# Grouped attention: the last head turned by pairs of groups into the score banks, one eviction on VectorE, the first half projected in the loop

## The diff under test

Head 5's eviction of PTb moves from ScalarE to VectorE, which does both of that head. The last head is transposed by pairs of groups, each pair into one score bank (Sb[0], Sb[1]); VectorE evicts the first pair and ScalarE the second, and the sums of the last head are taken by pairs. Each mask and each exponential now has its own count on its semaphore. The scales of the first half are transposed, evicted and applied inside the loop, and the first half of the output product stands between the two pairs of the last transposes; the scales are evicted by VectorE. The output goes to the second half of Ob instead of to Sb[1].

```diff
--- before.py
+++ after.py
@@ -54,6 +54,7 @@
 REP = 4
 BIG = 3.0e38
 NPR = 3
+TURNED_BY_DVE = (5,)
 F = 1024
 FC = F // P
 C_MLP = LAYERS * NCOL
@@ -216,6 +217,7 @@
         gq_done, gq_hi, gq_lo = sem("gq_done"), sem("gq_hi"), sem("gq_lo")
         g_scored, g_masked, g_exp, g_turned = sem("g_scored"), sem("g_masked"), sem("g_exp"), sem("g_turned")
         gpt_out, g_pv, g_rsum = sems("gpt_out", TC), sem("g_pv"), sem("g_rsum")
+        last_turned, last_out = sem("last_turned"), sems("last_out", 2)
         scale_spread, scale_turned, scale_out = sem("scale_spread"), sem("scale_turned"), sem("scale_out")
         og_ready, last_done = sem("og_ready"), sem("last_done")
         centered, shifted, stored = sem("centered"), sem("shifted"), sem("stored")
@@ -260,6 +262,14 @@
             if k % 2 == 0:
                 return Sb[half]
             return (Kb, Vb)[half][:, :, :].rearrange("p a b -> p (a b)")
+
+        def scale_place(a):
+
+            return Vb[:, 0, 0:Q] if a else Ob[:, Q:2 * Q]
+
+        def last_places(half):
+
+            return gPT[(KVH - 1) % 2].rearrange("p t (g q) -> p t g q", g=GR)[:, :, 2 * half:2 * half + 2, :]
 
         def grouped_turned(t):
 
@@ -623,13 +633,11 @@
             for k in range(4):
                 grouped_query_hi(k)
 
-            def grouped_exps(k):
-                for g in range(GR):
-
-                    act.wait_ge(g_masked, 2 * k + g // 2 + 1)
-                    ins = act.activation(gprob[k % NPR][:, g, :], gprob[k % NPR][:, g, :], ACT.Exp, scale=-1.0,
-                                         bias=gnmax[:, k, g:g + 1], accum_out=gsum[:, k, g:g + 1])
-                ins.then_inc(g_exp, 1)
+            def grouped_exp(k, g):
+                act.wait_ge(g_masked, GR * k + g + 1)
+                p = gprob[k % NPR][:, g, :]
+                act.activation(p, p, ACT.Exp, scale=-1.0, bias=gnmax[:, k, g:g + 1],
+                               accum_out=gsum[:, k, g:g + 1]).then_inc(g_exp, 1)
 
             def grouped_out(k):
 
@@ -640,16 +648,19 @@
                 act.activation(gPT[k % 2][:, 0, :].rearrange("p (g q) -> p g q", q=Q), grouped_turned(0),
                                ACT.Copy).then_inc(gpt_out[0], 1)
 
-            for k in range(KVH + 1):
-                if k < KVH:
-                    grouped_exps(k)
+            for k in range(KVH):
+                for g in range(GR):
+                    grouped_exp(k, g)
                 if k == 0:
                     for j in range(4, KVH):
                         grouped_query_hi(j)
-                if k:
+                if k and k - 1 not in TURNED_BY_DVE:
                     grouped_out(k - 1)
-            act.wait_ge(scale_turned, 1)
-            act.activation(out_scale, Sb[0][:, 0:NA * Q].rearrange("p (a q) -> p a q", a=NA), ACT.Copy).then_inc(scale_out, 1)
+
+            act.wait_ge(last_turned, 2)
+            act.wait_ge(g_pv, KVH - 2)
+            act.activation(last_places(1), Sb[1][:, :].rearrange("p (t g q) -> p t g q", t=TC, g=2),
+                           ACT.Copy).then_inc(last_out[1], 1)
 
 
         @block.vector
@@ -829,33 +840,36 @@
                 for half in range(2):
                     dve.wait_ge(g_scored, 2 * k + half + 1)
                     if k >= NPR:
-                        dve.wait_ge(g_turned, 2 * (k - NPR) + 2)
+                        dve.wait_ge(g_turned, TC * (k - NPR + 1))
                     for g in range(2 * half, 2 * half + 2):
-                        ins = dve.tensor_tensor_reduce(
+                        dve.tensor_tensor_reduce(
                             out=gprob[k % NPR][:, g, :], in0=grouped_scores(k, half)[:, g % 2 * S:(g % 2 + 1) * S],
                             in1=mask[:, :], scale=-1.0, scalar=BIG, op0=ALU.add, op1=ALU.min,
-                            accum_out=gnmax[:, k, g:g + 1])
-                    ins.then_inc(g_masked, 1)
-
-            def grouped_out(k):
-                dve.wait_ge(g_turned, TC * k + 2)
+                            accum_out=gnmax[:, k, g:g + 1]).then_inc(g_masked, 1)
+
+            def grouped_out(k, t):
+                dve.wait_ge(g_turned, TC * k + t + 1)
 
                 if k >= 2:
                     dve.wait_ge(g_pv, k - 1)
-                dve.tensor_copy(gPT[k % 2][:, 1, :].rearrange("p (g q) -> p g q", q=Q),
-                                grouped_turned(1)).then_inc(gpt_out[1], 1)
+                dve.tensor_copy(gPT[k % 2][:, t, :].rearrange("p (g q) -> p g q", q=Q),
+                                grouped_turned(t)).then_inc(gpt_out[t], 1)
 
             def grouped_reciprocals(a):
 
-                dve.wait_ge(g_exp, (a + 1) * K4)
+                dve.wait_ge(g_exp, GR * (a + 1) * K4)
                 dve.reciprocal(grsum[:, a * K4:(a + 1) * K4, :], gsum[:, a * K4:(a + 1) * K4, :]).then_inc(g_rsum, 1)
 
             def grouped_scaled(a):
 
                 dve.wait_ge(g_pv, (a + 1) * K4)
-                dve.wait_ge(scale_out, 1)
+                dve.wait_ge(scale_out, a + 1)
                 dve.tensor_tensor(Og[:, a, :], grouped_sum_bank(a)[:, 0:Q], out_scale[:, a, :],
                                   ALU.mult).then_inc(og_ready, 1)
+
+            def scales_out(a):
+                dve.wait_ge(scale_turned, a + 1)
+                dve.tensor_copy(out_scale[:, a, :], scale_place(a)).then_inc(scale_out, 1)
 
             mask_and_max(0)
             for k in range(2, 4):
@@ -869,13 +883,22 @@
                         grouped_query_lo(j)
                 if k == K4:
                     grouped_reciprocals(0)
-                if k == KVH - 1:
-                    grouped_reciprocals(1)
-                grouped_out(k)
-            for a in range(NA):
-                grouped_scaled(a)
+                if k == KVH - 2:
+                    scales_out(0)
+                    grouped_scaled(0)
+                if k < KVH - 1:
+                    if k in TURNED_BY_DVE:
+                        grouped_out(k, 0)
+                    grouped_out(k, 1)
+
+            grouped_reciprocals(1)
+            dve.wait_ge(last_turned, 1)
+            dve.wait_ge(g_pv, KVH - 2)
+            dve.tensor_copy(last_places(0), Sb[0][:, :].rearrange("p (t g q) -> p t g q", t=TC, g=2)).then_inc(last_out[0], 1)
+            scales_out(1)
+            grouped_scaled(1)
             dve.wait_ge(last_done, 1)
-            add_residual(4, Sb[1][:, 0:D])
+            add_residual(4, Ob[:, D:2 * D])
             moments(3)
             dve.wait_ge(var_ready, 4)
             dve.scalar_tensor_tensor(out=y, in0=x[:, :], scalar=mv[:, 0:1], in1=rows[:, R_GAMMA:R_GAMMA + D],
@@ -1118,7 +1141,7 @@
             def grouped_score(k):
 
                 if k >= 2:
-                    pe.wait_ge(g_masked, 2 * (k - 1))
+                    pe.wait_ge(g_masked, GR * (k - 1))
                 pe.wait_ge(kp_ready, k + 1)
                 pe.wait_ge(gq_lo, k + 1)
                 for half in range(2):
@@ -1135,7 +1158,7 @@
                 grouped_query(k)
 
             def grouped_turn(k):
-                pe.wait_ge(g_exp, k + 1)
+                pe.wait_ge(g_exp, GR * (k + 1))
                 for t in range(TC):
 
                     if k:
@@ -1144,6 +1167,31 @@
                         ins = pe.transpose(grouped_turned(t)[:, g, :], gprob[k % NPR][:, g, t * P:(t + 1) * P],
                                            ident)
                     ins.then_inc(g_turned, 1)
+
+            def last_turn(half):
+
+                k = KVH - 1
+                for g in range(2):
+                    pe.wait_ge(g_exp, GR * k + 2 * half + g + 1)
+                    for t in range(TC):
+                        out = Sb[half][:, (t * 2 + g) * Q:(t * 2 + g + 1) * Q]
+                        ins = pe.transpose(out, gprob[k % NPR][:, 2 * half + g, t * P:(t + 1) * P], ident)
+                ins.then_inc(last_turned, 1)
+
+            def last_sums(half):
+
+                pe.wait_ge(last_out[half], 1)
+                k = KVH - 1
+                for t in range(TC):
+                    for g in range(2 * half, 2 * half + 2):
+                        ins = pe.matmul(grouped_sum_bank(1)[g * VC:(g + 1) * VC, 0:Q], Vz[t][:, k * VC:(k + 1) * VC],
+                                        gPT[k % 2][:, t, g * Q:(g + 1) * Q], start=False, stop=(t == TC - 1))
+                return ins
+
+            def turn_scales(a):
+                pe.wait_ge(scale_spread, a + 1)
+                pe.transpose(scale_place(a), scale_rows[:, a, :, :, :].rearrange("p g k d -> p (g k d)"),
+                             ident).then_inc(scale_turned, 1)
 
             def grouped_sums(k):
 
@@ -1159,28 +1207,31 @@
             def grouped_output(a):
 
                 pe.wait_ge(og_ready, a + 1)
-                return pe.matmul(Sb[1][:, 0:D], Og[:, a, :], go_w[:, a, :], start=(a == 0), stop=(a == NA - 1))
+                return pe.matmul(Ob[:, D:2 * D], Og[:, a, :], go_w[:, a, :], start=(a == 0), stop=(a == NA - 1))
 
             for k in range(KVH):
```

(27 more changed lines are left out.)

## The computation

```python
q = q.reshape(b, l, KVH, GROUPS, HD).transpose(0, 2, 3, 1, 4)
k = k.reshape(b, s, KVH, HD).transpose(0, 2, 1, 3)
v = v.reshape(b, s, KVH, HD).transpose(0, 2, 1, 3)
scores = jnp.einsum('bkgld,bksd->bkgls', q, k) * scale
scores = scores + encoder_attention_mask[:, :, None, :, :]
attn = jax.nn.softmax(scores, axis=-1)
out = jnp.einsum('bkgls,bksd->bkgld', attn, v)
out = out.transpose(0, 3, 1, 2, 4).reshape(b, l, H)
out = out @ Wo + bo
x = out + hidden_state
# then a layernorm of x with gamma and beta
```

## Where the time went without the edit

| what | before |
|---|---|
| time, median of 3 runs | 172.85 us (172.61 to 174.04) |
| time of the profiled execution | 173.11 us |
| span of its slowest core (core 4) | 171.3 us |
| spans of cores 0 to 7 | 168.8, 170.3, 167.7, 170.7, 171.3, 170.6, 168.9, 170.4 us |
| mean granted TensorE clock of cores 0 to 7 | 0.979, 0.996, 0.996, 0.983, 0.947, 0.957, 0.996, 0.997 |
| granted clock from 156 to 162 us, core 4 and core 7 | 0.81 and 1.00 |
| TensorE busy in that stretch (6.00 us), core 4 and core 7 | 5.84 and 4.23 us |
| ScalarE busy in that stretch, core 4 and core 7 | 5.30 and 5.19 us |
| busy over the span of core 4: TensorE, VectorE, ScalarE, GpSimd | 88%, 64%, 63%, 45% |

### One profiled run, no edit

The page is one execution under the profiler, slowest core; times in us unless marked ns, Lnnn a source line. Parts: engine busy times, 40 slices in busy tenths (PEclk is TensorE's granted clock), DMA queues, the critical chain, the costliest instruction groups (busy, mean ns, idle before and its releaser), DMA issues.

```text
span 171.3 us, 3541 instructions; the slowest of 8 cores (167.7 to 171.3 us)
## 1 busy us (share of the span) xinstructions
PE 150.1 (88%) x1212; PEld 137.4 (80%) x1212; DVE 110.4 (64%) x308; ACT 107.1 (63%) x294; POOL 76.6 (45%) x78
## 2 busy tenths in 40 slices
PE   0398989999999999999889999999879798899970
PEld 0278989999999988999779998999659596587640
DVE  0246879779779776656877688677250169778442
ACT  2126694696696686263676867765276449999710
POOL 0054093562652858936096569200049896000001
PEclk9999999999999999999999999999999888678885
DMA  4999968999684599505995124694000000000000
GB/s 125 255 280 329 266 234 264 290 312 332 222 289 122 204 279 239 190 0 129 261 336 170 65 85 101 119 275 161 0 0 4 0 2 0 0 6 0 0 4 31
DMA packets 8657, 25.60 MB, mean 149 GB/s; under 512 B 1088, under 2 KB 1344, under 8 KB 8384
## 3 DMA queue, kind: packets, MB, share of 16 engines
q1 hardware_dynamic: 8496, 25.11, 49.1%
q10 hardware_dynamic: 144, 0.28, 0.9%
HBM read 25.25 MB, written 0.13 MB: 148 GB/s over the span
## 4 chain that ended last, share of the span: by engine, by line
PE 55%; ACT 15%; DMA 12%; DVE 9%; issue 4%; POOL 3%; POOLq 0%; SPq 0%; ACTq 0%; DVEq 0%
ACT wqo_ring L630 5%; PE Ob L985 5%; PE Qb L951 4%; DMA wqo_ring<-wo_dram 4%; DMA wkv_ring<-wkv_dram 4%; DMA first<-first_dram 4%; DVE prob L679 3%; PE PTb L974 3%; PE Kb L893 3%; PE Kb L895 3%; PE Kb L894 3%; PE Vb L893 3%; PE Vb L895 2%; PE Vb L894 2%; POOL wkvl L360 2%
## 5 line engine op out<-in xcount | busy, mean ns | idle before, releaser
L360 POOL TENSOR_TENSOR wkvl<-wkv_ring,wkvh 128x1024 fp32r<-128x1024 f32 (+1 forms) x15 | 34.5, 2301 | 40.2 <-ACT wkvh L500 32.8
L538 ACT ACTIVATE prob<-Sb,nmax 128x257 f32<-128x257 f32 x32 | 14.9, 472 | 12.2 <-DVE nmax L671 12.1
L484 ACT ACTIVATE keys_hi<-Kb 128x512 fp32r<-128x512 f32 x16 | 9.6, 599 | 17.7 <-PE Kb L895 14.5
L679 DVE TENSOR_SCALAR prob<-prob,rsum 128x256 f32<-128x256 f32 x32 | 19.7, 656 | 0.6
L893 PE MATMUL Kb<-cTh,wkvl 128*128 128x256 f32 x60 | 17.5, 292 | 1.0 <-POOL wkvl L360 0.9
L985 PE MATMUL Ob<-PT,values 128*128 128x128 f32 x128 | 17.3, 278 | 0.8 <-ACT PT L546 0.8
L893 PE MATMUL Vb<-wkvh,cTl 128*128 128x256 f32 x60 | 17.9, 299 | 0.0
L951 PE MATMUL Qb<-hT,wqo_ring 128*128 128x128 f32 x128 | 16.9, 275 | 0.6 <-ACT hT L551 0.6
L378 POOL TENSOR_TENSOR rstd<-rstd,minus_half 128x1 f32<-128x1 f32 x4 | 3.0, 748 | 31.1 <-DVE rstd L716 31.1
L894 PE MATMUL Kb<-cTl,wkvh 128*128 128x256 f32 x60 | 16.9, 281 | 0.0
L895 PE MATMUL Kb<-cTh,wkvh 128*128 128x256 f32 x60 | 16.9, 281 | 0.0
(11 more groups left out here) (154 smaller groups left out, 430.6 us busy)
## 6 DMA issues: line engine op xcount, KB each, us to landing
wkv_ring<-wkv_dram SPq DMA_DIRECT2D x13, 768.0 KB, 6.7
wqo_ring<-wq_dram SPq DMA_DIRECT2D x16, 256.0 KB, 6.8
wqo_ring<-wo_dram SPq DMA_DIRECT2D x16, 256.0 KB, 6.0
wkv_ring<-w_dram SPq DMA_DIRECT2D x2, 1024.0 KB, 9.8
wkv_ring<-wkv_dram SPq DMA_DIRECT2D x4, 256.0 KB, 7.5
wkv_ring<-wkv_dram SPq DMA_DIRECT2D x2, 512.0 KB, 10.0
rows<-rows_dram SPq DMA_DIRECT2D x1, 832.0 KB, 8.6
gw<-gw_dram SPq DMA_DIRECT2D x1, 640.0 KB, 7.5
```

What stands on the lines that cost most here:

```text
L360: pool.tensor_tensor(wkvl[i][:, part], wkv[J % RAW_KV][:, part], wkvh[i][:, part].bitcast(F32), ALU.subtract).then_inc(wkv_lo, 1)
L538: act.activation(prob[:, h, :], Sb[h][:, 0:T1], ACT.Exp, bias=nmax[:, h:h + 1], accum_out=sums[:, h:h + 1]).then_inc(exp_done, 1)
L679: ins = dve.tensor_scalar(prob[:, h, 0:S], prob[:, h, 0:S], rsum[:, h:h + 1], None, ALU.mult)
```

## A guess before measuring

ScalarE bounds full-clock cores, TensorE the slowest core: about 1.2 us gained on the former, 0 within 0.3 us on core 4, 0.3 to 1.2 us on other late cores; 0.6 us off the median gives 172.25 us, likely 171.5 to 173.1.

## Measured

The edit saved 0.58% of the run time.

The changed kernel takes 172.03 us (median of 20 runs), the kernel before 172.93 us on the same chip (median of 20). The ratio is 0.9942, with a 95% interval of 0.9924 to 0.996: 1.0 us less, the interval being 0.7 to 1.3 us. Slow runs, in which cores of one die are held at a lower clock, are left out of every ratio and stay in the medians.

What follows compares the result with a forecast made beforehand.

Steps and rivals of the forecast that it cites:

- ScalarE's moved eviction: Grouped attention: moving head 5's eviction from ScalarE to VectorE takes about 0.49 us off the path that ScalarE bounds at full clock.
- The last head in other banks: Last head's transposes need not wait for head 6's eviction, the next 0.49 us on the chain; filled gaps give 0.81 us.
- Half of the product leaves the end: Half of the output product, 1.15/2 = 0.57 us, leaves the end, but its work now stands before the last sums.
- some 0.4 us of waits around the scales and the end: At full clock, TensorE's waits around the scales and at the end go too, some 0.4 us.
- The sum for a core with full clock: Filled gaps give back 0.81 us once and waits some 0.4 us: about 1.2 us earlier on such a core.
- The slowest core: Core 4, at a lower TensorE clock, is bound by TensorE itself, so its sum is 0, within 0.3 us.
- VectorE's doubled eviction holding the next transposes: On core 4, VectorE's two evictions of 0.69 us for head 5 may hold the next transposes by 0.1 to 0.3 us.
- The way to the other side: VectorE's doubled eviction and the early half projection hold TensorE, 0.69 us each at core 4: 173.6 us; slower by over 1%, 0.04.

## Looking back

### Why the prediction was right, and where it was off

The forecast was 172.25 us, between 171.5 and 173.1 us, and within 1% of before; measured were 172.03 us and 0.58% less. The mechanism was right: TensorE waited for evictions behind ScalarE's exponentials. That the sum came out this close is partly luck, on a core with full clock and for the slowest core.

**The main cause.** TensorE no longer stands idle for evictions that ScalarE makes late. ScalarE's queue held the exponentials of head k ahead of the eviction of head k-1, and TensorE's transposes of the last two heads (6 and 7, counted from 0) each waited 0.8 us for it. With the last head transposed into the two score banks, which no eviction has to clear first, as the only change, the last eight transposes started at once and the stretch from the first exponential to the residual fell from 24.40 to 23.56 us, 0.84 us. With head 5's eviction on VectorE as the only change it fell by 0.48 us, to 23.92 us. Together they gave 23.08 us; the whole change gives 23.12 us. They account for the whole net gain of 1.28 us on a core with full clock.

**ScalarE's moved eviction, forecast at 0.49 us: right.** Alone it gave 0.48 us, and undone alone it took back 0.48 us. That holds on cores with full clock; more on the others below.

**The last head in other banks, forecast as the eviction it need not wait for and the filled gap of 0.81 us: right.** It gave 0.84 us alone. Taken back from the whole change it is worth only 0.38 us, since the first half of the output product, which now stands in the loop, would fill that same gap.

**Half of the product leaves the end, "1.15/2 = 0.57 us": wrong as a gain.** The prediction did say that this work now stands before the last sums, and left the term out of its sum, but it counted on the waits at the end going and put no cost on the move. With the product put back at the end alone, the stretch fell by another 0.44 us, to 22.68 us. TensorE has no gap left in the loop that the half could fill, and at the end it fills the 0.37 us in which VectorE scales the other half. What the forecast had as "some 0.4 us of waits around the scales and the end" is right for the scales: with both scales at the end the stretch was 0.40 us longer than with them in the loop, at the same place of the product. The two cancel: 0.40 us gained and 0.44 us lost.

**The sum for a core with full clock, 0.81 + 0.4 = about 1.2 us: close to 1.28 us by luck.** It counted one gap of 0.81 us. There were two, and the eviction and the banks together gave 0.48 + 0.84 = 1.32 us, 0.51 us more than it had. It had 0.4 us for the scales and the end, where the scales' 0.40 us less the early product's 0.44 us leave nothing. The two errors nearly cancel.

**The slowest core, forecast to gain nothing: this is why 0.6 us was forecast for the whole kernel where 1.0 us was measured.** The forecast took the core with a clock of 0.81, whose profile had the longest span, for the one that sets the median. Such cores are not what the median hangs on: of the 20 executions after the change, two had a core with a mean clock under 0.96, and they took 173.27 and 174.26 us; in 17 of the others the slowest core had a mean clock of 0.983 to 0.991, and in one 0.974. Of 26 executions of the kernel before on another chip, 25 had no core under 0.975, and took 172.62 to 173.87 us. For a core at 0.81 itself the forecast of no gain may well be right: in the two executions of the kernel before that are on record with a core at such a mean clock, its span was 171.3 and 172.2 us (mean clock 0.947 and 0.946), in the two after 171.4 and 172.4 us (0.945 both). That is no proof, as the start of the last layer differs from run to run and no core showed 0.81 through the tail in any of the seven later profiles. The Trainium skill has on the page "TensorE: Matmul & The Clock Gate", in its Part 1, a limiter that takes a whole die to 13/16 of the clock once three of its cores run dense matmuls; the 0.81 of this trace fits that number (13/16 is 0.8125), but here cores 4 and 5 had it while cores 6 and 7 of the same die stood at 1.00, so the trace doesn't bear out the whole die.

**VectorE's doubled eviction holding the next transposes, forecast at 0.1 to 0.3 us on a core with low clock: it shows on other cores.** On some cores the clock falls from 1.00 to 0.50, from TensorE's 2.4 to its 1.2 GHz level, early in the loop. After the change, core 1, stretches of 2 us (start and end, length, busy time and number of instructions of each engine, then TensorE's clock, the DMA share and GB/s):

```profile
144.00:146.00 2.00, 0.32 (x2) 0.00 (x0) 1.94 (x9) 2.00 (x9) 0.55 (x1) 1.00 0.00 0
146.00:148.00 2.00, 1.69 (x18) 1.36 (x22) 1.97 (x10) 2.00 (x9) 0.00 (x0) 0.74 0.00 0
148.00:150.00 2.00, 2.00 (x17) 1.32 (x9) 1.18 (x4) 2.00 (x10) 0.00 (x0) 0.50 0.00 0
150.00:152.00 2.00, 2.00 (x26) 1.59 (x25) 1.56 (x7) 1.96 (x7) 0.00 (x0) 0.90 0.01 4
```

TensorE had been nearly idle (0.32 of 2.00 us) just before it fell. It then runs behind, and with it the scores and the masks of the last head, behind which VectorE's evictions of head 5 stand. The timeline of that core, first VectorE and then TensorE:

```profile
157.67 0.69 DVE L855 COPY values<-PTb 128x512 f32<-128x512 f32 x1
```

```profile
158.50 0.63 PE L1167 MATMUL PTb<-small,wqo_ring 128*128 128x128 f32 x4 [0.31 <-DVE values L855]
```

Head 6's transposes wait 0.31 us for VectorE here. They start 17.87 us after the first exponential, against 17.34 us on core 0 with full clock; that is all of the 0.53 us by which the stretch is longer (23.65 us instead of 23.12 us). On the other two such cores, 2 and 6, the profile puts the same wait (0.30 and 0.32 us) down to ScalarE, but there too VectorE's eviction ended 0.15 us before the transposes began, as on core 1 (0.14 us). Before the change the same fall cost 0.01 and 0.17 us (24.41 and 24.57 us against 24.40): TensorE still waited 0.57 and 0.78 us at head 6, so by then it had caught up with ScalarE's queue. With head 5's eviction undone alone, two such cores took 23.61 and 23.76 us, about what the whole change takes there (23.65 us): beside the other parts, the moved eviction gains little or nothing where the clock falls. So these cores gain 0.76 to 0.92 us from the whole change, not 1.28 us (the forecast had 0.3 to 1.2 us for the late cores), and three of the eight were such cores in the profile after. That pulls the gain of the whole kernel below 1.28 us. How much it makes was not measured, and the interval of 0.7 to 1.3 us does not exclude 1.28 us itself: the time is that of the slowest of eight cores whose starts of this layer lie up to 3.4 us apart.

**The way to the other side**, VectorE's evictions and the half product both holding a TensorE without slack, 173.6 us: both costs exist. VectorE's eviction shows as a wait of 0.3 us on cores whose clock fell, and the early half product cost 0.44 us on cores with full clock; the waits that went were larger.

### What to carry to other kernels

Ask of each part of a change which idle time it fills; two parts that fill the same one do not add up, as the separate banks for the last head (0.84 us alone, 0.38 us beside the early half of the output product) show. Once an engine has no gaps left, moving its work ahead of the end gains nothing in itself, and work that was hiding another engine's step at the end is best left there: the half product cost 0.44 us by being early. For the slowest of several cores, measure a stretch that all cores have, sort the cores by clock, and don't take the slowest core of a single profile for the one that sets the median.

### What the runs showed of the hardware

The clock of TensorE fell to 0.50 on some cores, and not on others that do the same work, after the same idle time of about 2.0 us at the start of this loop (before the change 1.99 us on core 0, which fell, and 2.00 us on core 1, which did not; 1.65 us on core 4, at a clock of 0.81, which fell too): on 3 of 8 cores in the profile of before and on 3 of 8 after. What that fall costs hangs on the slack behind it. It cost 0.00 to 0.17 us in the five kernels here in which TensorE still waits for an eviction by ScalarE at head 6 or 7: the one before, those with only head 5's eviction or only the last head's banks changed, and those with either of these two taken back from the whole change. It cost 0.51 to 0.53 us in the three kernels that have no such wait: the whole change, the same with the half product back at the end, and the one with the moved eviction and the banks but the scales and the product at the end.
